# One addition of GpSimd put ahead of the scaling, in the second and last step of a unit

## The chip, the cores and the metric

The kernel runs on one core of a Trainium2 chip. TensorE multiplies matrices into PSUM, VectorE and ScalarE work on PSUM and SBUF, GpSimd on SBUF alone, and SyncE issues the DMAs. Each engine runs its own list of instructions in order, and semaphores tie the lists together. The metric is the device time of one execution in microseconds (us): 1555.14 us for the kernel before, the median of 3 runs (1553.92 to 1557.78).

## The reference, cut to what matters

The program is a macaron block over `x` of 8 sequences of 512 tokens with 128 features: half a feed-forward part, an attention part, and half a feed-forward part again. The "feed-forward" part is itself a small transformer of two layers with local attention, and it is here that the change lies:

```python
h = shift_token(x)
q, k, v = jnp.split(h @ wqkv, 3, axis=-1)      # 8 heads of 64
q = l2norm(q) * qs
k = l2norm(k) * ksc
q, k = rotary_xpos(q, k)       # k * cos / scale + rotate_half(k) * sin / scale
o = local_attention(q, k, v)   # windows of 64, softmax over 128 keys
x = x + o @ wo
# token shift, layer norm, a gated MLP, residual
...
x = x + 0.5 * ffn(layernorm(x))
x = x + attn(layernorm(x))
x = x + 0.5 * ffn(layernorm(x))
```

The rotation is linear, so the kernel rotates q and k first and divides by their norms afterwards.

## The kernel before, in words

**Units, steps, tiles.** A unit is one sequence in one layer: 2 layers by 8 sequences give 16 units in each of the two feed-forward halves (f = 0 and f = 1), with the attention part between them. A unit has four steps s = 0 to 3, and each step takes in one tile of 128 tokens. The work is software-pipelined. In step s, tile s gets its projections and rotation; tile s-2 (two steps back, across the unit's boundary) gets its scores and softmax; tile s-3 is multiplied by v and projected. The MLP of the unit two back is spread over the four steps.

**Copies of the code.** `pipeline` writes out units 0, 1 and 15 of a half by themselves, then a loop over units 2 to 9 and a second loop over units 10 to 14, then the drain. So there are two loop copies of the same unit: copy 1 runs 8 units and copy 2 runs 5 units in each half. Ahead of copy 2 GpSimd also splits the second layer's MLP weights (L1439).

**The way of q and k.** TensorE makes q, k and v in PSUM (L752). VectorE's `turned(n)` (n = 1 is k, n = 0 is q) multiplies the bank by the cosines into `t1` (L1148) and its halves swapped by the sines into `rot` (L1151), and raises `t_ready[n]`. GpSimd's `add(n)` (L1348) adds the two into `rot` and raises `added[n]`; `t1` and `rot` are on SBUF. ScalarE squares q and k, VectorE sums the squares (L1189). In steps 1 and 3 VectorE bounds the sums of two tiles (L1161, a small SBUF to SBUF instruction), ScalarE takes the inverse root by a logarithm and an exponential (L985, L987), and VectorE refines it in three small instructions, of which the last (L1170) raises `norm_step`. GpSimd then scales q and k of a tile with these norms (L1357) and raises `rot_ready`. In step s it scales the tile of the step above, s-1. TensorE turns the scaled tile (L759) in the step after that: k first, then q.

**Norms come in pairs.** The scaling of tile 0 (in step 1) waits for the norms that VectorE finishes late in step 1, and that of tile 2 (in step 3) for those it finishes late in step 3. The scalings of tile 1 (in step 2) and tile 3 (in step 0 of the next unit) use norms that are there already.

**GpSimd's list, step by step.** The scaling of tile s-1; `add(1)` of tile s; in step 0 four small instructions for a layer norm (L1364 to L1369), which wait for VectorE's means and variances (`mv`, L1224); the softmax probabilities of tile s-2 times their inverse sums (L1375, two instructions), which wait for VectorE's reciprocals `rs` (L1246); `add(0)` of tile s; and one addition to `Y` at the end of step 1 (L1384, a bias) and of step 3 (L1389, the residual of the MLP). The instructions behind a wait stay in line.

**Who waits for what.** VectorE's `turned(n)` of the next step waits for `added[n]`, since it overwrites `t1`. TensorE waits for `rot_ready` before it turns, and for `pn_done` (L1375) before it turns the probabilities one step later (L766). SyncE waits for `y_final` (L1389) before it fetches the rows of a later unit.

Of the kernel before, what the change touches and what calls it, by code (L numbers as in the profile page):

```python
# [117 lines left out]
def build(nc, t, out):  # L118
    with ExitStack() as ctx:  # L119
# [153 lines left out]
        def slot(u):  # L273
            return bass.ds(u % YSLOTS, 1)
# [5 lines left out]
        def pipeline(eng, body, after={}):  # L280


            nothing = lambda: None
            body(0, True, False, False)
            after.get(0, nothing)()
            body(1, True, True, False)
            after.get(1, nothing)()
            with eng.Fori(2, SEQS + 2) as i:
                body(i, True, True, True)
            after.get(SEQS + 1, nothing)()  # L290
            with eng.Fori(SEQS + 2, UNITS - 1) as i:
                body(i, True, True, True)
            body(UNITS - 1, True, True, True)
            body(UNITS, False, True, True)
            body(UNITS + 1, False, False, True)
# [44 lines left out]
        def norm_base(f, i):  # L340

            return 2 * LN_OPS + (UNITS * f + i) * LN_BODY
# [992 lines left out]
        @block.gpsimd  # L1335
        def _(pool):
            def body(f, i, U0, U1, U2):
                unit = UNITS * f + i
                g0 = TILES * unit
                for s in range(TILES):  # L1340
                    gA, gS_ = g0 + s, g0 + s - 2
                    qs, sc = (U0 if s >= 2 else U1), (U0 if s >= 1 else U1)
                    ts, tn = (s - 2) % TILES, (s - 1) % TILES

                    def add(n):

                        pool.wait_ge(t_ready[n], 2 * gA + 2)
                        nc.gpsimd.tensor_tensor(rot[:, s, n, :], t1[:, n, :, :].rearrange("p h d -> p (h d)"), rot[:, s, n, :],  # L1348
                                                ALU.add).then_inc(added[n], 1)

                    if sc:

                        pool.wait_ge(norm_step, PAIR_OPS * (2 * unit + (0, 1, 1, 2)[s]))
                        for n in range(2):
                            pool.wait_ge(added[n], gA)
                        both = rot[:, tn, :, :].rearrange("p n (h d) -> p (n h) d", h=HEADS)
                        nc.gpsimd.tensor_tensor(both, both, rn[:, tn // 2, (tn % 2) * 2 * HEADS:(tn % 2 + 1) * 2 * HEADS]  # L1357
                                                .unsqueeze(2).to_broadcast([P, 2 * HEADS, DH]), ALU.mult).then_inc(rot_ready, 1)
                    if U0:
                        add(1)  # L1360
                    if s == 0 and U2:

                        pool.wait_ge(ln_step, norm_base(f, i - 2) + LN_BODY)
                        nc.gpsimd.tensor_tensor(var[:, :], mv[:, :, 1], epsilon[:, :], ALU.add).then_inc(rstd_ready, 1)  # L1364
                        nc.gpsimd.tensor_tensor(mean[:, :], mv[:, :, 0], minus_one[:, :], ALU.mult).then_inc(rstd_ready, 1)  # L1365
                        pool.wait_ge(rstd_ready, 4 * (unit - 2) + 2)
                        nc.gpsimd.tensor_tensor(rstd[:, :], var[:, :], minus_half[:, :], ALU.pow).then_inc(rstd_ready, 1)  # L1367
                        pool.wait_ge(rstd_ready, 4 * (unit - 2) + 3)
                        nc.gpsimd.tensor_tensor(shift[:, :], mean[:, :], rstd[:, :], ALU.mult).then_inc(rstd_ready, 1)  # L1369
                    if qs:  # L1370

                        pool.wait_ge(rs_ready, gS_ + 1)
                        for b in range(2):
                            p4 = pr[:, ts % 2, 4 * b:4 * b + 4, :]
                            nc.gpsimd.tensor_tensor(p4, p4, rs[:, 4 * b:4 * b + 4].unsqueeze(2).to_broadcast([P, 4, P]),  # L1375
                                                    ALU.mult).then_inc(pn_done, 1)
                    if U0:
                        add(0)
                    if s == 1 and U2:

                        pool.wait_ge(h2_in, SHIFTED * (unit - 1))
                        y = Y[:, bass.ds(((i - 2) % YSLOTS) * TILES, TILES), :]
                        bias = b2[:, bass.ds((i - 2) // SEQS, 1), :].rearrange("p a d -> p (a d)")
                        nc.gpsimd.tensor_tensor(y, y, bias.unsqueeze(1).to_broadcast([P, TILES, D]), ALU.add).then_inc(b2_added, 1)  # L1384
                    if s == 3 and U2:

                        pool.wait_ge(ff_evac, unit)
                        pool.wait_ge(b2_added, unit - 1)  # L1388
                        nc.gpsimd.tensor_tensor(Y4[:, slot(i - 2 + SEQS), :].rearrange("p a n -> p (a n)"), ff[:, :],  # L1389
                                                Y4[:, slot(i - 2), :].rearrange("p a n -> p (a n)"), ALU.add).then_inc(y_final, 1)  # L1390

            def split(l):

                pool.wait_ge(w_hi, l + 1)
                nc.gpsimd.tensor_tensor(wqkv_lo[:, l, :], wqkv_in[:, l, :], wqkv_hi[:, l, :].bitcast(F32), ALU.subtract).then_inc(w_lo, 1)

            def after_first():
                for l in range(1, DEPTH):
                    split(l)
                pool.wait_ge(tables_set, SETS)  # L1400

            def middle_norms():

                done = [0]

                def step(out, a, b, op, after=None):
                    if after is not None:
                        pool.wait_ge(pool_norm, after)
                    nc.gpsimd.tensor_tensor(out, a, b, op).then_inc(pool_norm, 1)
                    done[0] += 1  # L1410
                    return done[0]

                for kind, seqs in ((0, range(SEQS - 1, SEQS)), (1, range(SEQS)), (2, range(SEQS))):
                    for j in seqs:
                        cols4 = slice(j * TILES, (j + 1) * TILES)
                        v, ra, rb, sh = varA[:, cols4], rstdA[:, cols4], rstdB[:, cols4], shiftA[:, cols4]
                        d = tmpA[:, 0, cols4]
                        pool.wait_ge(moments, TILES * ((0 if kind == 0 else SEQS * (kind - 1) + j + 1) + 1))
                        k = step(v, mvA[:, cols4, 1], (epsilon, tiny, epsilon)[kind][:, :], ALU.add)
                        k = step(ra, v, minus_half[:, :], ALU.pow, k)  # L1420
                        if kind != 1:
                            n = step(sh, mvA[:, cols4, 0], minus_one[:, :], ALU.mult)
                            n = step(sh, sh, ra, ALU.mult, n)
                        if kind == 0:
                            k = step(d, ra, ra, ALU.mult)
                            k = step(d, d, mvA[:, cols4, 1], ALU.mult, k)
                            k = step(d, d, tiny[:, :], ALU.add, k)
                            k = step(rb, d, minus_half[:, :], ALU.pow, k)
                            k = step(rb, rb, ra, ALU.mult, k)
                        pool.wait_ge(pool_norm, done[0])  # L1430
                        pool.sem_inc(norms[kind], 1)

            split(0)
            pool.wait_ge(tables_set, EARLY_SETS)
            pool.wait_ge(zeros_set, ZEROS)
            def mlp_weights(f, layer):

                pool.wait_ge(w1_hi_set, DEPTH * f + layer + 1)
                nc.gpsimd.tensor_tensor(w1_lo[:, :], w1all[:, layer, :], w1_hi[:, :].bitcast(F32), ALU.subtract).then_inc(w1_lo_set, 1)  # L1439

            for f in range(2):
                pipeline(pool, lambda i, *parts: body(f, i, *parts),
                         {**({0: after_first} if f == 0 else {}), 1: lambda: mlp_weights(f, 0), SEQS + 1: lambda: mlp_weights(f, 1)})
                if f == 0:
                    middle_norms()
# [46 lines left out]
```

## Time and profile before

| what | value |
|---|---|
| median of 3 runs | 1555.14 us |
| the profiled execution | 1556.52 us |
| its span, first to last instruction | 1554.7 us |
| busy: PE | 1376.0 us, 89% |
| busy: ACT | 1158.7 us, 75% |
| busy: DVE | 1105.5 us, 71% |
| busy: POOL | 986.8 us, 63% |
| mean granted clock of TensorE | 0.974 |

PE is TensorE, ACT is ScalarE, DVE is VectorE, POOL is GpSimd. Busy time is the time in which an engine had an instruction of its own running, and its share is an average over a start, two pipelined halves with an attention part between them, and the drains. The profiled execution took 1.8 us more than its span, before the first instruction and behind the last. A loop unit lasts some 40 us, so a step is about 10 us.

### The profile page before, as it was taken

How to read it: one execution, taken by the hardware profiler on the slowest of the kernel's cores; microseconds unless marked ns; L12 is line 12 of the kernel's file. 1: busy time of each engine (PE TensorE's matmuls, PEld its weight loads, DVE VectorE, ACT ScalarE, POOL GpSimd, SP SyncE). 2: the span in 40 equal slices, each digit the busy share in tenths (PEclk: the TensorE clock that was granted, in tenths of full speed). 3: DMA queues.
4: the chain of work that ended last, by engine and by line, in shares of the span. 5: the costliest groups of instructions: out<-in, count | busy, mean ns of one | idle time of the engine just before them, and what ended most of it. 6: DMA issues, size and time to landing. Idle time of an engine off the chain costs nothing. (4 is left out here: it accounts for less than half of the span.)

```text
span 1554.7 us, 43007 instructions
## 1 busy us (share of the span) xinstructions
PE 1376.0 (89%) x15320; PEld 1124.0 (72%) x15320; DVE 1105.5 (71%) x2362; ACT 1158.7 (75%) x3590; POOL 986.8 (63%) x899
## 2 busy tenths in 40 slices
PE   3679999999999999985879779999999999999985
PEld 2558777777777777774857567777777777787774
DVE  6857777777777777766745567777777777777763
ACT  2588888888888888862445588888888888888872
POOL 2566777777777777752102467777777777777772
PEclk9799999999999999997999899999999999999998
DMA  5011111111111111100000111111111111111111
GB/s 209 21 32 29 37 34 37 37 37 37 37 38 38 37 37 37 31 18 5 1 1 1 31 32 39 38 37 37 36 31 37 37 38 38 37 37 37 31 22 61
DMA packets 89687, 56.39 MB, mean 36 GB/s; under 512 B 72720, under 2 KB 72848, under 8 KB 89488
## 3 DMA queue, kind: packets, MB, share of 16 engines
q1 hardware_dynamic: 88410, 55.16, 15.4%
q8 instruction: 43, 0.70, 0.2%
q10 hardware_dynamic: 1206, 0.29, 0.1%
q14 instruction: 28, 0.23, 0.1%
HBM read 7.21 MB, written 2.10 MB: 6 GB/s over the span
## 5 line engine op out<-in xcount | busy, mean ns | idle before, releaser
L1357 POOL TENSOR_TENSOR rot<-rot,rn 128x1024 f32<-128x1024 f32 x128 | 243.5, 1902 | 290.7 <-DVE rn L1170 284.0
L994 ACT ACTIVATE pr<-ps,nmax 128x128 f32<-128x128 f32 x1024 | 360.8, 378 | 14.5 <-DVE nmax L1195 14.5
L1348 POOL TENSOR_TENSOR rot<-t,rot 128x512 f32<-128x512 f32 x256 | 327.6, 1280 | 16.6 <-DVE rot L1151 16.6
L1375 POOL TENSOR_TENSOR pr<-pr,rs 128x512 f32<-128x512 f32 x256 | 261.6, 1043 | 63.9 <-DVE rs L1246 63.9
L1148 DVE TENSOR_TENSOR t<-ps,ropeL 128x512 f32<-128x512 f32 x256 | 175.3, 685 | 101.2 <-ACT sq L1001 86.4
L994 ACT ACTIVATION_READ_ACCUMULATOR pr<-ps,nmax 128x1 f32 x1024 | 223.6, 218 | 0.0
L752 PE MATMUL ps<-wqkv_hi,hT_hi 128*128 (+1 forms) x384 | 176.0, 458 | 27.3 <-DVE rot L1151 13.6
L1195 DVE TENSOR_REDUCE nmax<-ps 128x8 f32<-128x1024 f32 x128 | 156.5, 1223 | 40.4 <-PE ps L832 37.1
L1151 DVE TENSOR_TENSOR rot<-ps,ropeL 128x512 f32<-128x512 f32 x256 | 174.2, 680 | 0.0
L759 PE MATMUL ps<-ids,rot 128*128 128x128 f32 x1024 | 143.4, 279 | 33.5 <-POOL rot L1357 32.3
L759 PEld LDWEIGHTS ps<-ids,rot 128*128 128x128 f32 x1024 | 120.6, 143 | 62.1 <-POOL rot L1357 47.2
L832 PE MATMUL ps<-kT,qT 64*64 64x128 f32 x4096 | 139.7, 274 | 21.6 <-ACT qT L1009 21.6
L752 PE MATMUL ps<-wqkv_hi,hT_lo 128*128 (+1 forms) x384 | 155.1, 404 | 0.0
L1189 DVE TENSOR_REDUCE ss<-sq 128x16 f32<-128x1024 f32 x128 | 154.8, 1209 | 0.0
L752 PE MATMUL ps<-wqkv_lo,hT_hi 128*128 (+1 forms) x384 | 154.5, 402 | 0.0
L766 PE MATMUL ps<-ids,pr 128*128 128x128 f32 x1024 | 146.2, 280 | 5.0 <-POOL pr L1375 4.9
L889 PE MATMUL ps<-pT,Vm 128*64 128x64 f32 x2048 | 133.5, 228 | 17.8 <-DVE pT L1175 13.3
L832 PEld LDWEIGHTS ps<-kT,qT 64*64 64x64 f32 x4096 | 115.7, 133 | 41.2 <-issue 35.8
L1132 DVE SCALAR_TENSOR_TENSOR yT<-ps,cols,gS 128x512 f32<-128x512 f32 (+1 forms) x96 | 71.4, 745 | 97.6 <-PE ps L741 55.2
L862 PE MATMUL ps<-wo,oT 128*128 (+1 forms) x1024 | 136.2, 276 | 2.1 <-DVE hT_lo L1255 2.1
L766 PEld LDWEIGHTS ps<-ids,pr 128*128 128x128 f32 x1024 | 111.7, 141 | 32.9 <-issue 20.4
L889 PEld LDWEIGHTS ps<-pT,Vm 128*64 128x64 f32 x2048 | 108.3, 137 | 36.9 <-issue 29.7
(172 smaller groups left out, 3042.6 us busy)
## 6 DMA issues: line engine op xcount, KB each, us to landing
Vm<-Vs SPq DMA_DIRECT2D x224, 128.0 KB, 2.3
yst<-Y SPq DMA_DIRECT2D x32, 128.0 KB
h<-Y SPq DMA_DIRECT2D x30, 128.0 KB
yst<-Y SPq DMA_DIRECT2D x32, 112.0 KB
h<-Y SPq DMA_DIRECT2D x32, 112.0 KB
out<-X SPq DMA_DIRECT2D x8, 256.0 KB, 2.0
Y<-in_wqkv SPq DMA_DIRECT2D x2, 768.0 KB, 7.1
X<-in_x SPq DMA_DIRECT2D x1, 1536.0 KB, 6.8
```

The costliest lines, as they stand in the source:

```text
L752: mm = nc.tensor.matmul((bQ, bK, bV)[n], h[:, s * P:(s + 1) * P], w[:, layer, n * INNER:(n + 1) * INNER].rearrange("p a n -> p (a n)"), st ...
L759: mm = nc.tensor.transpose(bT[n][:, c * P:(c + 1) * P], rot[:, ts, n, c * P:(c + 1) * P], eye[:, :])
L766: mm = nc.tensor.transpose(bT[b][:, n * P:(n + 1) * P], pr[:, tp % 2, 4 * b + n, :], eye[:, :])
L832: mm = nc.tensor.matmul(bS[h][toks, pair * P:(pair + 1) * P], qT[head, pair, toks], kT[head, pair, ts * P + w * WINDOW:ts * P + w * WINDOW ...
L889: mm = nc.tensor.matmul(bT[0][head, pair * P + w * WINDOW:pair * P + (w + 1) * WINDOW], (Vs if w else Vm)[:, tp, pair * P + h * DH:pair * ...
L994: e = nc.scalar.activation(pr[:, ts % 2, b, :], bS[h][:, pair * P:(pair + 1) * P], ACT.Exp, bias=nmax[:, 4 * h + pair:4 * h + pair + 1], a ...
L1148: nc.vector.tensor_tensor(t1[:, n, :, :], bank.rearrange("p (h d) -> p h d", h=HEADS), cosines.unsqueeze(1).to_broadcast([P, HEADS, DH]), ...
L1151: nc.vector.tensor_tensor(rot[:, s, n, :].rearrange("p (h c d) -> p h c d", h=HEADS, c=2), bank.rearrange("p (h c d) -> p h c d", h=HEADS, ...
L1195: nc.vector.tensor_reduce(nmax[:, :], bS2, AX.X, ALU.max, negate=True).then_inc(nmax_ready, 1)
L1348: nc.gpsimd.tensor_tensor(rot[:, s, n, :], t1[:, n, :, :].rearrange("p h d -> p (h d)"), rot[:, s, n, :], ALU.add).then_inc(added[n], 1)
L1357: nc.gpsimd.tensor_tensor(both, both, rn[:, tn // 2, (tn % 2) * 2 * HEADS:(tn % 2 + 1) * 2 * HEADS] .unsqueeze(2).to_broadcast([P, 2 * HEA ...
L1375: nc.gpsimd.tensor_tensor(p4, p4, rs[:, 4 * b:4 * b + 4].unsqueeze(2).to_broadcast([P, 4, P]), ALU.mult).then_inc(pn_done, 1)
```

## The change

In steps 1 and 3 (`s % 2`), GpSimd runs `add(1)`, the addition for k of the step's own tile, in front of the scaling of the tile of the step above. In steps 0 and 2 the order stays. No instruction is added or taken away, and the lists of the other engines are the same.

```diff
--- before.py
+++ after.py
@@ -1348,6 +1348,8 @@
                         nc.gpsimd.tensor_tensor(rot[:, s, n, :], t1[:, n, :, :].rearrange("p h d -> p (h d)"), rot[:, s, n, :],
                                                 ALU.add).then_inc(added[n], 1)
 
+                    if U0 and s % 2:
+                        add(1)
                     if sc:
 
                         pool.wait_ge(norm_step, PAIR_OPS * (2 * unit + (0, 1, 1, 2)[s]))
@@ -1356,7 +1358,7 @@
                         both = rot[:, tn, :, :].rearrange("p n (h d) -> p (n h) d", h=HEADS)
                         nc.gpsimd.tensor_tensor(both, both, rn[:, tn // 2, (tn % 2) * 2 * HEADS:(tn % 2 + 1) * 2 * HEADS]
                                                 .unsqueeze(2).to_broadcast([P, 2 * HEADS, DH]), ALU.mult).then_inc(rot_ready, 1)
-                    if U0:
+                    if U0 and s % 2 == 0:
                         add(1)
                     if s == 0 and U2:
 
```

## Rows read from the trace of the kernel before

**Rows 1.** The page, span and busy time of the first engine.

```profile
span 1554.7 us, 43007 instructions
...
PE 1376.0 (89%) x15320; PEld 1124.0 (72%) x15320; DVE 1105.5 (71%) x2362; ACT 1158.7 (75%) x3590; POOL 986.8 (63%) x899
```

**Rows 2.** Costliest group of GpSimd: busy us, mean ns | idle us before, releaser.

```profile
L1357 POOL TENSOR_TENSOR rot<-rot,rn 128x1024 f32<-128x1024 f32 x128 | 243.5, 1902 | 290.7 <-DVE rn L1170 284.0
```

**Rows 3.** Waits, whole span: waiter, releaser, us in total, times, longest.

```profile
PE ps L759 <- POOL rot L1357: 32.3, 34, 1.6
...
DVE t L1148 <- POOL rot L1348: 12.8, 5, 3.3
```

**Rows 4.** GpSimd's timeline, a unit of copy 1: start, duration, idle before.

```profile
365.70 1.27 POOL L1348 TENSOR_TENSOR rot<-t,rot 128x512 f32<-128x512 f32 x1
372.09 1.90 POOL L1357 TENSOR_TENSOR rot<-rot,rn 128x1024 f32<-128x1024 f32 x1 [5.13 <-DVE rn L1170]
373.95 1.28 POOL L1348 TENSOR_TENSOR rot<-t,rot 128x512 f32<-128x512 f32 x1
375.19 2.04 POOL L1375 TENSOR_TENSOR pr<-pr,rs 128x512 f32<-128x512 f32 x2
...
385.96 1.28 POOL L1348 TENSOR_TENSOR rot<-t,rot 128x512 f32<-128x512 f32 x1
390.96 1.90 POOL L1357 TENSOR_TENSOR rot<-rot,rn 128x1024 f32<-128x1024 f32 x1 [3.73 <-DVE rn L1170]
...
394.06 2.05 POOL L1375 TENSOR_TENSOR pr<-pr,rs 128x512 f32<-128x512 f32 x2
...
402.12 0.20 POOL L1364 TENSOR_TENSOR var<-mv,epsilon 128x4 f32<-128x4 f32 x1 [0.45 <-DVE mv L1224]
```

**Rows 5.** VectorE's timeline, the same unit.

```profile
363.95 0.68 DVE L1151 TENSOR_TENSOR rot<-ps,ropeL 128x512 f32<-128x512 f32 x1
...
365.79 1.21 DVE L1161 TENSOR_SCALAR ss<-ss 128x32 f32<-128x32 f32 x1
366.92 1.21 DVE L1195 TENSOR_REDUCE nmax<-ps 128x8 f32<-128x1024 f32 x1
...
387.21 0.18 DVE L1161 TENSOR_SCALAR ss<-ss 128x32 f32<-128x32 f32 x1
387.77 1.23 DVE L1195 TENSOR_REDUCE nmax<-ps 128x8 f32<-128x1024 f32 x1 [0.38 <-PE ps L832]
...
393.50 0.20 DVE L1246 RECIPROCAL rs<-sums 128x8 f32<-128x8 f32 x1 [0.77 <-ACT pr L994]
...
405.89 1.21 DVE L1161 TENSOR_SCALAR ss<-ss 128x32 f32<-128x32 f32 x1
```

**Rows 6.** TensorE's timeline, the same unit, and one instruction of unit 10.

```profile
374.05 0.66 PE L759 MATMUL ps<-ids,rot 128*128 128x128 f32 x4 [0.94 <-POOL rot L1357]
...
378.43 0.66 PE L766 MATMUL ps<-ids,pr 128*128 128x128 f32 x4
...
394.87 1.03 PE L759 MATMUL ps<-ids,rot 128*128 128x128 f32 x8
...
446.86 0.66 PE L766 MATMUL ps<-ids,pr 128*128 128x128 f32 x4 [0.20 <-POOL pr L1375]
```

**Rows 7.** ScalarE's timeline, step 3 of the same unit.

```profile
391.48 0.59 ACT L1047 COPY ff<-ps 128x512 f32<-128x512 f32 x1 [0.74 <-PE ps L777]
```

**Rows 8.** VectorE and GpSimd, step 1 of units of copy 2.

```profile
565.79 0.18 DVE L1161 TENSOR_SCALAR ss<-ss 128x32 f32<-128x32 f32 x1
565.81 1.29 POOL L1348 TENSOR_TENSOR rot<-t,rot 128x512 f32<-128x512 f32 x1
605.62 0.18 DVE L1161 TENSOR_SCALAR ss<-ss 128x32 f32<-128x32 f32 x1
```

**Rows 9.** GpSimd and VectorE behind unit 0 of the first half.

```profile
60.44 3.42 POOL L1395 TENSOR_TENSOR wqkv_lo<-Y,wqkv_hi 128x1536 fp32r<-128x1536 f32 x1
60.45 3.45 DVE L314 TENSOR_SCALAR meanA<-tmpA 128x24 f32<-128x24 f32 x1
```

## The prediction

> **What bounds the kernel now.** I read the page first: TensorE is busy in 1376.0 of 1554.7 us, GpSimd in 986.8 [rows 1]. The reader is to see that an engine with a third of its time idle does not hold the end by its amount of work, so what matters is what each of its idle stretches waits for. The group of the scaling says that: 284.0 of its 290.7 us of idle time end with VectorE's last norm instruction, L1170 [rows 2]. This is the time into which the change puts an addition of 1.28 us. Next the table of waits, read from the other side, for who waits for GpSimd: TensorE waits 32.3 us for scaled tiles, 34 times, and VectorE 12.8 us for an addition, but in only 5 places [rows 3]. Last the timelines of one unit of copy 1. From one L1161 of step 1 to the next (365.79 and 405.89) it takes 40.10 us [rows 5]; in copy 2 (565.79 to 605.62) it takes 39.83 [rows 8]. In the unit, TensorE's one wait for GpSimd is 0.94 us, in step 2, at the turning of tile 0 (374.05) [rows 6]. That tile's scaling began at 372.09, after GpSimd had stood idle for 5.13 us until L1170 [rows 4]. So the wait is VectorE's and not GpSimd's: the order of GpSimd's list does not set it.
>
> **The change, part by part.** It moves 2 additions in each of 32 units, 64 of 256. None is added or removed.
>
> *The addition itself.* In step 1 its inputs are there when L1151 ends, at 363.95 + 0.68 = 364.63 [rows 5]. GpSimd finishes the work of step 0 at 365.70 + 1.27 = 366.97 [rows 4]. The moved wait for `t_ready` is therefore already met. It would put the scaling behind it in line, but costs nothing here. The addition runs from about 366.9 to 368.2, and the scaling still starts at 372.09, since L1170 releases it. The same holds in step 3: addition from 385.96 + 1.24 = 387.20 to 388.48, scaling at 390.96 [rows 4]. (1.24 is the distance from the addition at 373.95 to the next instruction at 375.19; it is a little less than the duration.) Cost on the path: 0. Should this cover go, it is 1.28 us on each of 64 scalings.
>
> *What comes earlier in step 1.* The probabilities started at 375.19 and can start at 373.95, 1.24 us earlier, and so do `add(0)`, the bias and the scaling of tile 1 behind them. TensorE takes these probabilities at 378.43, with no wait, when they had been done since 375.19 + 2.04 = 377.23 [rows 4, 6]. It takes tile 1 one step later, and the only wait for a scaled tile in this unit is the one of 0.94 us in step 2. Gain on the path: 0. GpSimd has the 1.24 us as more idle time ahead of step 2's probabilities, which wait for `rs`.
>
> *What comes earlier in step 3.* The scaling ends at 390.96 + 1.90 = 392.86, but the probabilities then need `rs`, done at 393.50 + 0.20 = 393.70 [rows 4, 5]. They start some 0.06 later, at 393.76 and not 394.06: 0.3 us earlier, not 1.24. All that follows up to step 0 moves by these 0.3, and there GpSimd waits 0.45 us for `mv` already (402.12) [rows 4]. It will wait 0.75 and go on at the same moment. Gain: 0. What is late next is in both cases VectorE (`rs`, `mv`).
>
> *Units where GpSimd is on the path.* In unit 10 of each half the weight split comes in between, GpSimd is late, and TensorE waits 0.20 us for probabilities (446.86) [rows 6]. The 0.3 us gained in the step 3 before it takes this wait away: 2 x 0.2 = 0.4 us.
>
> *Starts of the halves.* VectorE's 5 waits for an addition, 12.8 us [rows 3], lie in units 0 and 1 and at the first loop unit, and the earlier `add(1)` takes them away nearly whole. Above, their gain is 12.8; below, 0, where the next instruction waits for TensorE or ScalarE anyway. The nearest row for that is a wait of `nmax` for TensorE's scores, which is there in a loop unit too (387.77, 0.38 us) [rows 5]: VectorE is early in its squares and rotations and then stands at the scores, and these hang on the turned tile, not on the addition. I take 0. Behind unit 0 GpSimd's list is on the path once: the split L1395 of 3.42 us holds up VectorE's L314 for 3.45 us [rows 9], in a chain that ends in the rotary tables. GpSimd reaches the split up to 1.24 us earlier, less what VectorE itself comes late by (below). Between 0 and 1.24 I take 0.4.
>
> *The shared resource.* L1161 normally takes 0.18 us (387.21), and 1.21 us where a GpSimd instruction began just ahead of it (365.79 against 365.70) [rows 4, 5]. It then ends 0.03 us behind that instruction: 367.00 against 366.97. Where it began 0.02 ahead, as in copy 2 (565.79 against 565.81), it took 0.18 [rows 8]. So one of the two waits for the other's end, and the first one goes first. The change puts an addition beside L1161 in step 3: at 387.20 against 387.21 in copy 1, a dead heat. If L1161 loses, it ends at 388.51 and not at 387.39, 1.12 us late. The next instruction, `nmax`, follows a held-up L1161 1.13 us after its start (365.79, 366.92) [rows 5]: at 388.34 to 388.44 and not at 387.77, so 0.57 to 0.67 late. ScalarE's exponentials are late by as much at most. They lead to L1047, ahead of which ScalarE stood idle for 0.74 us waiting for TensorE [rows 7], so they fit; `rs` behind them keeps its time. The scaling of tile 2 moves from 390.96 to about 391.6 and ends at 393.5, and TensorE turns it at 394.87 [rows 4, 6]. Cost if L1161 loses: between 0 and 1.12 us a unit, and I take 0, since the cover is 0.74 against 0.67. At the starts I count nothing more for it.
>
> The Trainium skill ("SBUF — State Buffer", section "Who interferes with whom") says that VectorE and GpSimd share a port pair under an exclusive lock: whichever of the two starts first holds it for its whole instruction and the other blocks, but only for certain VectorE instructions, `tensor_scalar` in a two-port mode and those with two SBUF inputs among them. L1161's 0.18 and 1.21 us agree. This rule speaks against the change, which fills the quiet time in which L1161 of step 3 ran; what it would cost by the rule is the third rival below.
>
> **Sum.** -0.4 (unit 10, twice) - 0.4 (first start) = -0.8 us. The profiled execution took 1556.52 us, its span 1554.7 and 1.8 around it, and it is 1.4 us above the median of the runs, 1555.14. 1556.52 - 0.8 = 1555.7; on the median, 1554.3 us.
>
> **The rivals.**
>
> *1, faster: TensorE's wait was GpSimd's after all.* For it: GpSimd is named in all of the 32.3 us [rows 3]. Then they go, 1554.3 - 32 = 1522 us. Against it: the 5.13 us of idle time ahead of that scaling [rows 4]. Chance 0.04.
>
> *2, faster: copy 1 goes over to the pace of copy 2.* In step 1, L1161 is 0.09 us behind an addition in copy 1 and loses; in copy 2 it is 0.02 ahead and wins [rows 4, 5, 8]. A shift of 0.11 us would free it, 40.10 - 39.83 = 0.27 us a unit, 16 units: 4.3, so 1550.0 us. Against it: GpSimd's place in step 0 is set by `mv` and does not move. Chance 0.07.
>
> *3, slower: the addition holds up L1161 in step 3, and the path feels it.* It happens where the addition starts ahead of L1161, and decides from the point where `nmax` is more than 0.74 us late [rows 7]. By the unit's rate for the hold-up in step 1, 0.27 us, over the 16 units of copy 1: 4.3, so 1558.6 us; with all 1.12 us on the path, 17.9, so 1572 us. For it: the dead heat at 387.20. Against it: the idle times of step 3 [rows 5, 7]. Chance 0.11, half of it above 1559.8.
>
> *4, slower within the measurement: copy 2 loses its 0.02 us in step 1.* 10 units by 0.27 is 2.7, so 1557.0 us. Chance 0.07.
>
> *5, the change doesn't do what it says*, because `t_ready` comes too late to use the idle time: 1555.1 us. Against it: 364.63 against 366.97. Chance 0.02.
>
> **How the numbers follow.** The forecast keeps 0.69. A measurement of this kernel tells a change from none at about 0.3%, 4.7 us, so at 1550.5 and 1559.8 us. Faster by more: rival 1 and half of rival 2, 0.08. Slower by more: half of rival 3 (0.055) and 0.02 for a start that loses where I counted 0, some 0.08. The rest, 0.84, is no change. The range takes in rivals 2, 4, 5 and the lower price of rival 3: 1550.0 to 1559.0 us.
>
> **What would show it.** In the profile after: the idle time ahead of the scaling falls from 290.7 by nearly 64 x 1.24 = 79 us, and that ahead of the probabilities in steps 2 and 3 and ahead of L1364 grows. TensorE's 32.3 us at L759 stay. The distances between the L1161 of step 1 stay at 40.1 and 39.8. VectorE's 12.8 us for L1348 shrink. The L1161 of step 3 in copy 1 shows either 0.18 or about 1.3 us, with the same distance between units: if that distance grows with it, rival 3 was right. A shift of the L1161 of step 1 against `add(0)` would make the prediction wrong in either direction.

## The result, and the profile after

The kernel after takes 1550.47 us (median of 20 runs, 1546.4 to 1554.48), the kernel before 1555.5 us beside it (20 runs). The ratio is 0.9973, with a 95% interval of 0.9964 to 0.9981: a gain of 0.27%, some 4.2 us (3.0 to 5.6). (The medians lie 5.0 us apart; I go by the ratio and its interval.) I had forecast 0.8 us. The time lies inside the range, but the gain is five times the sum that I made for it, and most of it came in a place where I had put down nothing. That the range held is luck: its lower end came from the second rival, which did not happen.

The profiled execution took 1550.49 us, its span 1548.7. Lines of the code below the moved call are two further down: the scaling is L1359, the probabilities L1377, the first small instruction of the layer norm L1366. The page, span, busy time and the groups of the scaling and of the probabilities (busy us, mean ns | idle us before, releaser):

```profile
span 1548.7 us, 42955 instructions
...
PE 1378.3 (89%) x15320; PEld 1127.3 (73%) x15320; DVE 1122.7 (72%) x2362; ACT 1160.1 (75%) x3590; POOL 988.2 (64%) x899
...
L1359 POOL TENSOR_TENSOR rot<-rot,rn 128x1024 f32<-128x1024 f32 x128 | 243.6, 1903 | 209.2 <-DVE rn L1170 202.3
...
L1377 POOL TENSOR_TENSOR pr<-pr,rs 128x512 f32<-128x512 f32 x256 | 261.7, 1043 | 124.6 <-DVE rs L1246 124.6
```

The idle time ahead of the scaling fell from 290.7 [rows 2] to 209.2 us, by 81.5. The work of each engine is much what it was [rows 1]. VectorE's 17 us more are covered by the instruction L1161: its 64 rows add up to 51.7 us, against 28.9 before, and 18.6 us of the difference lie in step 3 (below). The waits of the whole span (waiter, releaser, us in total, times, longest):

```profile
POOL rot L1359 <- DVE rn L1170: 202.3, 64, 5.4
POOL pr L1377 <- DVE rs L1246: 124.6, 64, 6.1
...
PE ps L759 <- POOL rot L1359: 28.3, 34, 1.7
ACT logs L985 <- DVE ss L1161: 27.3, 24, 6.0
```

TensorE's 32.3 us for scaled tiles [rows 3] are 28.3 now, again in 34 places: 0.12 us less in each on average. VectorE's 12.8 us for an addition are gone altogether. One unit of copy 1, GpSimd (start, duration, idle before):

```profile
359.00 0.20 POOL L1366 TENSOR_TENSOR var<-mv,epsilon 128x4 f32<-128x4 f32 x1 [0.72 <-DVE mv L1224]
...
362.67 2.49 POOL L1348 TENSOR_TENSOR rot<-t,rot 128x512 f32<-128x512 f32 x2
368.93 1.90 POOL L1359 TENSOR_TENSOR rot<-rot,rn 128x1024 f32<-128x1024 f32 x1 [3.76 <-DVE rn L1170]
370.79 2.04 POOL L1377 TENSOR_TENSOR pr<-pr,rs 128x512 f32<-128x512 f32 x2
...
382.80 2.51 POOL L1348 TENSOR_TENSOR rot<-t,rot 128x512 f32<-128x512 f32 x2
388.31 1.90 POOL L1359 TENSOR_TENSOR rot<-rot,rn 128x1024 f32<-128x1024 f32 x1 [3.00 <-DVE rn L1170]
390.62 2.04 POOL L1377 TENSOR_TENSOR pr<-pr,rs 128x512 f32<-128x512 f32 x2 [0.41 <-DVE rs L1246]
```

VectorE, the same unit of the kernel after:

```profile
362.77 1.21 DVE L1161 TENSOR_SCALAR ss<-ss 128x32 f32<-128x32 f32 x1
...
368.66 0.19 DVE L1170 SCALAR_TENSOR_TENSOR rn<-rtmp,rn 128x32 f32<-128x32 f32 x1
...
384.05 1.30 DVE L1161 TENSOR_SCALAR ss<-ss 128x32 f32<-128x32 f32 x1
385.27 1.21 DVE L1195 TENSOR_REDUCE nmax<-ps 128x8 f32<-128x1024 f32 x1
...
388.03 0.19 DVE L1170 SCALAR_TENSOR_TENSOR rn<-rtmp,rn 128x32 f32<-128x32 f32 x1
390.34 0.20 DVE L1246 RECIPROCAL rs<-sums 128x8 f32<-128x8 f32 x1 [0.63 <-ACT pr L994]
...
408.60 0.19 DVE L1170 SCALAR_TENSOR_TENSOR rn<-rtmp,rn 128x32 f32<-128x32 f32 x1
```

And VectorE's L1170 in the same unit of the kernel before, and in the next:

```profile
371.68 0.19 DVE L1170 SCALAR_TENSOR_TENSOR rn<-rtmp,rn 128x32 f32<-128x32 f32 x1
...
411.78 0.19 DVE L1170 SCALAR_TENSOR_TENSOR rn<-rtmp,rn 128x32 f32<-128x32 f32 x1
```

Two distances are to be read here. From one L1170 of step 1 to the next it is 411.78 - 371.68 = 40.10 us before and 408.60 - 368.66 = 39.94 after: this unit is 0.16 us shorter (0.13 in the mean, below). And from the end of L1170 to the scaling that waits for it: 372.09 [rows 4] - 371.87 = 0.22 us before, 368.93 - 368.85 = 0.08 us after. I call this second distance the lag. It fell by 0.14 us in step 1 and in step 3 of every loop unit, and TensorE's wait at the turning of tile 0 fell with it, from 0.94 [rows 6] to 0.82:

```profile
370.89 0.66 PE L759 MATMUL ps<-ids,rot 128*128 128x128 f32 x4 [0.82 <-POOL rot L1359]
```

What lies in the lag stands in the rows of GpSimd's sequencer (POOLq), taken by line of the code in a short stretch around the scaling (count, shortest/middle/longest ns, first and last start). In the kernel before, L1355, from 371 to 373 us:

```profile
L1355 POOLq ALU_OP  x2: 32/32/32, 371.9 to 372.6; - x2
L1355 POOLq EVENT_SEMAPHORE  x1: 17/17/17, 372.0 to 372.0; - x1
```

And in the kernel after, L1357 and L1355, from 361 to 365 us:

```profile
L1357 POOLq EVENT_SEMAPHORE  x1: 2247/2247/2247, 361.7 to 361.7; - x1
...
L1355 POOLq FUSED_REGOPS  x1: 37/37/37, 361.7 to 361.7; - x1
```

In the kernel before the sequencer comes to the wait for the norms first. When they are there, at 371.87, it goes through a register instruction at 371.9 and an event at 372.0, both of the wait for the additions (L1355), and then the scaling starts at 372.09. (The other ALU_OP of the first row, at 372.6, belongs to the scaling of step 2.) In the kernel after the register instruction and the event are done with at 361.7 to 364.0, while the additions run, and nothing but the scaling stands behind the norms.

The code of the kernel after still writes the wait for the norms first (L1355), so the order of the lines does not decide this. By the semaphores that the trace names for each row, the wait for the norms hangs in the loop units of the kernel before on that register instruction between the two waits, and in steps 1 and 3 of the kernel after on the scaling itself, with no register instruction between. In the units written out by themselves it hangs on the scaling in the kernel before already, and the lag is 0.08 us there. Why the move takes the register instruction away no run tests. The Trainium skill ("Perfetto Trace Analysis", section "Identifying Dependency Chains") says that an instruction which waits on several engines may have event instructions with the other conditions put in front of it; these rows agree, and the experiments below show what their place costs.

### The profile page after: what moved, and what is told of

It reads as the page before. It is cut to its first block and busy times, and to the rows that moved or that the text cites. A ratio compares the mean times of both kernels' runs of the same rounds, so it can differ in the third digit from the quotient of the medians.

```text
span 1548.7 us, 42955 instructions
## 1 busy us (share of the span) xinstructions
PE 1378.3 (89%) x15320; PEld 1127.3 (73%) x15320; DVE 1122.7 (72%) x2362; ACT 1160.1 (75%) x3590; POOL 988.2 (64%) x899
## 5 line engine op out<-in xcount | busy, mean ns | idle before, releaser
L1359 POOL TENSOR_TENSOR rot<-rot,rn 128x1024 f32<-128x1024 f32 x128 | 243.6, 1903 | 209.2 <-DVE rn L1170 202.3
L1377 POOL TENSOR_TENSOR pr<-pr,rs 128x512 f32<-128x512 f32 x256 | 261.7, 1043 | 124.6 <-DVE rs L1246 124.6
L759 PE MATMUL ps<-ids,rot 128*128 128x128 f32 x1024 | 143.5, 279 | 29.5 <-POOL rot L1359 28.3
L766 PE MATMUL ps<-ids,pr 128*128 128x128 f32 x1024 | 146.9, 282 | 4.3 <-POOL pr L1377 4.3
L766 PEld LDWEIGHTS ps<-ids,pr 128*128 128x128 f32 x1024 | 112.7, 142 | 32.1 <-issue 21.0
```

The costliest lines, as they stand in the source:

```text
L759: mm = nc.tensor.transpose(bT[n][:, c * P:(c + 1) * P], rot[:, ts, n, c * P:(c + 1) * P], eye[:, :])
L766: mm = nc.tensor.transpose(bT[b][:, n * P:(n + 1) * P], pr[:, tp % 2, 4 * b + n, :], eye[:, :])
```

## The experiments

One theory is that the gain is this lag, and has nothing to do with when the additions run. The rival is that the earlier additions make it, by what they let start earlier. The table gives for each kernel the lag in steps 1 and 3 of the loop units, the mean distance from L1170 of step 1 to the next one in copy 1 (without the first distance of each half, 40.0 to 40.3 us with L1161) and in copy 2, and from unit 9 to unit 10, across the weight split. In copy 2 there are two values: one where L1161 of step 1 is held up behind an addition (1.32 us), one where it runs freely (0.18).

| kernel | lag, steps 1 / 3 | copy 1 | copy 2, held up / free | unit 9 to 10 | ratio to before, 95% |
|---|---|---|---|---|---|
| before, three profiles | 0.22 / 0.22 | 40.09 to 40.10 | 40.03 / 39.83 | 40.17 | 0.9999 (0.9988 to 1.0009) |
| after, two profiles | 0.08 / 0.08 | 39.95 to 39.98 | 39.90 / 39.83 | 39.77 to 39.80 | 0.9973 (0.9964 to 0.9981) |
| waits reordered alone | 0.08 / 0.08 | 39.98 | 39.90 / - | 39.92 | 0.9979 (0.9969 to 0.9989) |
| step 1 alone | 0.08 / 0.22 | 39.98 | 39.90 / 39.85 | 40.03 | 0.9980 (0.9971 to 0.9990) |
| step 3 alone | 0.22 / 0.08 | 40.11 | 40.03 / 39.83 | 39.90 | 0.9990 (0.9977 to 1.0002) |
| after, lag put back | 0.26 / 0.26 | 40.14 | 40.07 / 39.85 | 39.97 | 1.000 (0.999 to 1.001) |
| after, no L1161, longer logarithm | 0.08 / 0.08 | 40.03 | - / 39.96 | 40.19 | 0.9982 (0.9970 to 0.9993) |
| before, no L1161, longer logarithm | 0.22 / 0.22 | 40.02 | - / 39.96 | 40.42 | 0.9986 (0.9977 to 0.9995) |
| after, no L1161 | 0.08 / 0.08 | 39.90 | - / 39.83 | 40.04 | 0.9956 (0.9943 to 0.9970) |
| before, no L1161 | 0.22 / 0.22 | 39.90 | - / 39.83 | 40.31 | 0.9971 (0.9959 to 0.9982) |

**The waits reordered, nothing moved.** The kernel before, in which the scaling waits for the two additions first and for the norms last:

```diff
-                        pool.wait_ge(norm_step, PAIR_OPS * (2 * unit + (0, 1, 1, 2)[s]))
                         for n in range(2):
                             pool.wait_ge(added[n], gA)
+                        pool.wait_ge(norm_step, PAIR_OPS * (2 * unit + (0, 1, 1, 2)[s]))
```

> The kernel before with its order of additions as it was; only the waits ahead of the scaling are written in another order, the two for the additions first and the one for the norms last. Theory 1 (the list of waits): the changed kernel is faster because its scaling starts 0.09 us behind the last norm instruction and no longer 0.22, since nothing is left to be done behind the wait for the norms. Then this kernel has it too: lag 0.09 in steps 1 and 3, units of copy 1 at 39.95 and not 40.09 us, copy 2 at 39.83, about 2.2 us less in all, ratio about 0.9985; L1161 of step 3 stays at 0.18 us. Theory 2 (the addition out of the way): the gain comes from probabilities and additions 1.24 us earlier. Then this kernel is as before: 40.09, ratio 1.000.

It took 1551.88 us. L1170, and the scaling that follows it, in this kernel:

```profile
371.04 0.19 DVE L1170 SCALAR_TENSOR_TENSOR rn<-rtmp,rn 128x32 f32<-128x32 f32 x1
...
411.00 0.19 DVE L1170 SCALAR_TENSOR_TENSOR rn<-rtmp,rn 128x32 f32<-128x32 f32 x1
```

```profile
371.31 1.90 POOL L1357 TENSOR_TENSOR rot<-rot,rn 128x1024 f32<-128x1024 f32 x1 [4.98 <-DVE rn L1170]
```

The lag is 371.31 - 371.23 = 0.08 us and the unit 39.96, with every addition where it was: GpSimd still idles 4.98 us ahead of the scaling. The order of two waits alone gives most of the gain. In the units written out by themselves the same edit did the opposite: there the wait for the norms now stands in an event ahead of the scaling, and the lag went from 0.08 to 0.17 us.

**The move in one of the two steps.** In the first kernel the condition is `s == 1`, in the second `s == 3`:

```diff
-                    if U0 and s % 2:
+                    if U0 and s == 1:
                         add(1)
...
-                    if U0 and s % 2 == 0:
+                    if U0 and s != 1:
                         add(1)
```

> The addition goes ahead of the scaling in step 1 alone. Theory 1: TensorE's one wait for a scaled tile is that of step 2, for the tile scaled in step 1, so the whole gain of a loop unit is here: copy 1 at 39.95, ratio about 0.998, L1161 of step 3 at 0.18 us. If the hold-up of L1161 in step 3 cost the changed kernel anything, these units are shorter than its 39.95. Theory 2: about half the gain, 40.02.

> The addition goes ahead of the scaling in step 3 alone. Theory 1: the scaling of tile 2 starts sooner behind its norms but nobody waits for that tile, so copy 1 stays at 40.09, with L1161 of step 3 held up to about 1.3 us at no cost; only unit 10 of each half gains some 0.25 us, ratio about 0.9997. Theory 2: about half the gain, 40.02. Rival 3 of the prediction (the hold-up is on the path): units longer than 40.09, up to 41.2.

They took 1552.62 and 1552.82 us, and the intervals of their ratios overlap, so the times alone do not tell the two steps apart; the distances do. The lag falls in the step that is changed and in no other. In copy 1 the 0.13 us come from step 1 alone (39.98 against 40.11): it is tile 0, scaled in step 1, for which TensorE stands still. What step 3 gives lies at unit 10: 40.17 to 39.90. And in the kernel with step 3 alone L1161 of step 3 is held up (1.29 us) while copy 1 stays at 40.11, within 0.02 us of before: that hold-up costs next to nothing.

**The lag put back.** The kernel after, its norms waited for last, with two increments of an unused semaphore between this wait and the scaling, in steps 1 and 3:

```diff
+                        pool.wait_ge(norm_step, PAIR_OPS * (2 * unit + (0, 1, 1, 2)[s]))
+                        if U0 and s % 2:
+                            pool.sem_inc(lag, 1)
+                            pool.sem_inc(lag, 1)
```

> The changed kernel with two increments of an unused semaphore between the wait for the norms and the scaling, in steps 1 and 3. Theory 1: the lag behind the last norm instruction grows again from 0.09 to about 0.2 us, and copy 1 goes back to about 40.05 to 40.1, though the additions are where the change puts them; ratio about 0.9995. Theory 2: the additions are as early as in the changed kernel, so 39.95 and ratio 0.9973.

It took 1555.39 us, as the kernel before. VectorE's last norm instruction, which is L1171 here, and the scaling:

```profile
368.36 0.19 DVE L1171 SCALAR_TENSOR_TENSOR rn<-rtmp,rn 128x32 f32<-128x32 f32 x1
...
408.49 0.19 DVE L1171 SCALAR_TENSOR_TENSOR rn<-rtmp,rn 128x32 f32<-128x32 f32 x1
```

```profile
368.81 1.90 POOL L1363 TENSOR_TENSOR rot<-rot,rn 128x1024 f32<-128x1024 f32 x1 [3.93 <-DVE rn L1171]
```

With a lag of 368.81 - 368.55 = 0.26 us the unit takes 40.13, though all additions run early. The three lags lie on a line: in copy 1 39.95, 40.09 and 40.14 us are 39.87 us and the lag, to 0.01 us, and in the held-up units of copy 2 39.90, 40.03 and 40.07 are 39.81 and the lag. Where L1161 runs freely in copy 2, 39.83 to 39.85 us do not follow the lag at all. So the theory of the lag holds, the rival falls in the loop units of copies 1 and 2, and a new question stands: the lag counts only in units in which L1161 of step 1 is held up.

**L1161 taken away.** To see this, ScalarE's logarithm took over the scale and the small constant, on the kernel after and on the kernel before:

```diff
-                        act.wait_ge(norm_step, PAIR_OPS * p + 1)
-                        nc.scalar.activation(logs[:, :], ss[:, pair, :], ACT.Ln).then_inc(log_done, 1)
+                        act.wait_ge(ss_done, gA + 1)
+                        nc.scalar.activation(logs[:, :], ss[:, pair, :], ACT.Ln, bias=least[:, :], scale=SS_SCALE).then_inc(log_done, 1)
...
-                    if s % 2 and U0:
-                        bounded_sums()
```

> The kernel after, with VectorE's instruction L1161 taken out in all steps: ScalarE's logarithm takes the scale and the small constant itself (the constant is now added to the sum of squares and not used as its lower bound), and starts when the sums are done. GpSimd's list is the one of the kernel after. Theory H (the hold-up of L1161 behind an addition costs the path something in step 1, 0.07 us a unit with the norms' wait last, and nothing in step 3): the units of copy 1 go from 39.95 to 39.83-39.89 us, those of copy 2 from 39.85 to 39.83, some 1 to 2 us less than the kernel after in all, ratio to the kernel before 0.996-0.997. Rival theory F (the hold-up is free in both steps, since L1170 is set by VectorE's own list): copy 1 stays at 39.95, ratio 0.997. The distance from the end of L1170 to the scaling stays at 0.08 us in both.

> The kernel before, with the same edit: L1161 taken out in all steps, its work done by ScalarE's logarithm. GpSimd's list is the one of the kernel before, so that the distance from the end of L1170 to the scaling stays at 0.22 us. Theory H (the hold-up costs the path some 0.1 to 0.25 us a unit in step 1 of copy 1, as the held-up units of copy 2 in the one-step runs suggest): copy 1 goes from 40.09 to 39.85-39.99, copy 2 stays at 39.83, 2 to 4 us less than before in all, ratio 0.9975-0.999. Rival theory F (it is free, and the difference of the two copies comes from elsewhere): copy 1 stays at 40.09, ratio 1.000.

They took 1552.68 and 1553.22 us. Neither theory had this: with L1161 gone the units are alike for both lags, 40.03 and 40.02 us, but copy 2 is longer than with it, 39.96 against 39.83. The logarithm itself takes longer in this form, 0.33 us (middle of 64) against 0.24, and I took it that this had made ScalarE the bound. So the edit was made again with the logarithm as it was. Nothing takes the place of L1161:

```diff
-SS_SCALE = float(2 ** 18)
+SS_SCALE = 1.0
...
-                        act.wait_ge(norm_step, PAIR_OPS * p + 1)
+                        act.wait_ge(ss_done, 2 * p + 2)
                         nc.scalar.activation(logs[:, :], ss[:, pair, :], ACT.Ln).then_inc(log_done, 1)
...
-                    if s % 2 and U0:
-                        bounded_sums()
```

> The kernel after, with L1161 taken out in all steps and nothing put in its place: the power of two by which it scales the sums is set to 1 here and in the tables of the rotation, and its lower bound is left out. ScalarE's logarithm is the one of the kernel after (0.25 us; with scale and constant it took 0.34). Theory S (the units of 40.03 and 39.96 us without L1161 came from the logarithm, 0.09 us longer on a path that goes through ScalarE; the hold-up has a price in step 1): copy 1 at 39.80-39.90 and copy 2 at 39.80-39.87 us, ratio to the kernel before 0.995-0.9965. Rival theory F (the hold-up is free, and the two copies differ by something else): copy 1 stays at 39.95 or above, copy 2 at 39.83-39.96, ratio 0.997-0.998.

> The kernel before, with the same edit. The distance from the end of L1170 to the scaling stays at 0.22 us. Theory S: copy 1 goes from 40.09 to 39.80-39.95 us, copy 2 stays at 39.80-39.87, ratio to the kernel before 0.9965-0.998; if the distance of 0.22 us still costs where the hold-up is gone, it comes out above the same edit on the kernel after by up to 0.14 us a unit. Rival theory F: copy 1 stays at 40.09, ratio 1.000.

They took 1547.16 and 1549.55 us. VectorE of the kernel before without L1161, where the last norm instruction is L1165 and `nmax` L1188:

```profile
361.46 1.21 DVE L1184 TENSOR_REDUCE ss<-sq 128x16 f32<-128x1024 f32 x1
362.89 1.22 DVE L1188 TENSOR_REDUCE nmax<-ps 128x8 f32<-128x1024 f32 x1 [0.23 <-PE ps L832]
364.03 1.28 DVE L1170 COPY pT<-ps 128x512 f32<-128x512 f32 x2
365.82 0.69 DVE L1198 TENSOR_TENSOR h2T_lo<-ps,h2T_hi 128x512 fp32r<-128x512 f32 x1 [0.51 <-ACT h2T_hi L1035]
...
368.26 0.19 DVE L1165 SCALAR_TENSOR_TENSOR rn<-rtmp,rn 128x32 f32<-128x32 f32 x1
...
408.16 0.19 DVE L1165 SCALAR_TENSOR_TENSOR rn<-rtmp,rn 128x32 f32<-128x32 f32 x1
```

The unit takes 39.90 us with a lag of 0.22 and with one of 0.08. The 2.4 us between the two kernels are not in the loop units: by one profile of each, 3.1 us lie between unit 0 and unit 1 of the first half, where executions of one program differ by 2 (below), and 0.5 in unit 10. In step 1 VectorE now waits 0.23 and 0.51 us for others. In the kernel before these stretches are filled: L1161 at 365.79, `nmax` at 366.92 [rows 5], and VectorE's rows behind them without an idle time ahead of any:

```profile
368.06 1.27 DVE L1175 COPY pT<-ps 128x512 f32<-128x512 f32 x2
369.25 0.68 DVE L1205 TENSOR_TENSOR h2T_lo<-ps,h2T_hi 128x512 fp32r<-128x512 f32 x1
369.85 0.28 DVE L1180 TENSOR_TENSOR Y<-ps,Y 128x128 f32 x1
...
371.24 0.17 DVE L1166 TENSOR_TENSOR rtmp<-rn 128x32 f32<-128x32 f32 x1
```

So I read the path in copy 1 in this way: an addition holds up L1161 by about a microsecond, this makes VectorE's list of step 1 the bound, the list ends in L1170, and the scaling and TensorE's turning follow with the lag. The hold-up cost 40.09 - 39.90 = 0.19 us a unit with the lag of 0.22, and 39.95 - 39.90 = 0.05 with 0.08. These differences also hold the 0.18 us of L1161 itself; copy 2 has the hold-up without that, in kernels that keep L1161: 40.03 - 39.83 = 0.20 with the lag of 0.22, 39.90 - 39.83 = 0.07 with 0.08. That the way from the turning back to VectorE's next step 1 closes the circle is argued from these distances; no row shows it. What sets the 39.90 us, and why copy 2 without L1161 is at 39.83, stays open.

**The same programs once more.** By the loop units alone the first four kernels should come out about 2 us above what they measured. Was my profile of the kernel before a typical one?

> The kernel before, unchanged, as one of the kernels to be compared: what a comparison makes of no change. By the loop units alone the kernels with changed waits or order should come out some 2 us above what was measured; theory N: this rest is scatter of the start, which takes about 32.5 or about 36 us up to the first L1170 of a pair by when the weights land (the split L1395 starting beside L336 or behind it). Then the ratio here is 1.000 within 0.001, and a new profile of this same program may show either start. Rival theory P: the start belongs to the program, the kernel before always has the long one; then its profile shows 35.6 us again. In both the units stay at 40.09 and 39.83 us.

> The kernel before once more, for a third profile of it. Theory N: first L1170 of a pair at 32.5 or 35.6 us, not always the same; theory P: 35.6 us. Units 40.09 and 39.83 us.

> The kernel after once more, for a second profile of it. Theory N: first L1170 of a pair at 32.5 or 35.6 us; theory P: 32.5 us. Units of copy 1 at 39.95 us, the first unit of copy 2 at 39.77, and the distance from the end of L1170 to the scaling 0.08 us, as in its first profile.

The kernel before against itself gave 0.9999. Its second profile, VectorE in copy 2:

```profile
567.98 1.33 DVE L1161 TENSOR_SCALAR ss<-ss 128x32 f32<-128x32 f32 x1
573.98 0.19 DVE L1170 SCALAR_TENSOR_TENSOR rn<-rtmp,rn 128x32 f32<-128x32 f32 x1
...
614.01 0.19 DVE L1170 SCALAR_TENSOR_TENSOR rn<-rtmp,rn 128x32 f32<-128x32 f32 x1
```

And GpSimd at that place:

```profile
567.99 1.28 POOL L1348 TENSOR_TENSOR rot<-t,rot 128x512 f32<-128x512 f32 x1
```

The same program whose copy 2 ran at 39.83 us with a free L1161 [rows 8] runs here at 40.03, with L1161 held up. Of the ten L1161 of step 1 in the units 11 to 15 of both halves, none was held up in the first profile of the kernel before, nine in the second and four in the third; after, four and eight. That is a part of what was missing: the profile that I had shows copy 2 at its best. The expectation that copy 2 would stand at 39.83 us was a miss.

The start scatters as well, whatever the kernel. VectorE and GpSimd in the first profile of the kernel before:

```profile
7.63 4.21 DVE L336 TENSOR_SCALAR Y<-X,mean,rstd 128x128 f32<-128x128 f32 x4
...
7.80 3.46 POOL L1395 TENSOR_TENSOR wqkv_lo<-Y,wqkv_hi 128x1536 fp32r<-128x1536 f32 x1 [7.35 <-ACT wqkv_hi L1095]
```

And in its third:

```profile
7.75 1.12 DVE L336 TENSOR_SCALAR Y<-X,mean,rstd 128x128 f32<-128x128 f32 x4
...
9.65 3.42 POOL L1395 TENSOR_TENSOR wqkv_lo<-Y,wqkv_hi 128x1536 fp32r<-128x1536 f32 x1 [9.21 <-ACT wqkv_hi L1095]
```

Where the split begins beside L336, L336 takes 4.21 us and not 1.12, and the first L1170 comes at 35.6 us and not at some 32.5. The kernel before showed 35.6, 35.6 and 32.7, the kernel after 32.5 twice; but the kernels with the waits reordered and with the longer logarithm after also showed the long start. So 3.2 of the 6.0 us between the two profiled spans say nothing of the change.

## Why the prediction missed the size

**The step that failed: "the scaling still starts at 372.09, since L1170 releases it".** I took the 0.22 us behind L1170's end as a given. 0.14 us of them were the sequencer's register instruction and event behind the norms' wait, and the move takes these away; the sum had no term for them. The sentence ahead of it, that GpSimd's order does not set TensorE's wait of 0.94 us, was right for the additions and wrong for these 0.14. By the means of the profiles: copy 1 1.8 us in 14 distances (0.13 in most, 40.10 to 39.97); unit 10 twice 0.39 (40.17 to 39.78), 0.8; copy 2 0.3, with a scatter of 2 between executions; the first units of the second half 0.4. That is 3.3 us, of which my sum had 0.4 (unit 10). From the first L1170 to the end it is 1519.1 us before (mean of three) and 1515.9 after (mean of two), 3.2 us. The measured 4.2 (3.0 to 5.6) agrees; up to a microsecond of it is not assigned to a place.

**What came earlier in step 1, in step 3.** In step 1 the probabilities start 370.79 - 368.66 = 2.13 us behind L1170, and 375.19 - 371.68 = 3.51 before: 1.24 of the order and 0.14 of the lag. In step 3 they now wait 0.41 us for `rs`, as forecast, and at `mv` GpSimd waits 0.72 us where I had said 0.75. These gains were rightly put at nothing: the kernel with the waits reordered has none of them, and its units of copy 1 are at most 0.03 us longer than those of the kernel after.

**Unit 10.** I had 0.2 us a half. It came to 0.39, of which 0.25 came with the waits reordered (40.17 to 39.92) and 0.15 with the earlier addition (39.92 to 39.77). For these 0.15 the mechanism is the one that I described, and TensorE's 0.20 us at L766 are gone.

**The starts.** VectorE's 12.8 us are gone, and that they were worth little is borne out so far as the scatter lets one say it: from unit 0 to unit 1 it was 52.8, 54.6 and 52.5 us before, 53.4 twice after. The 0.4 us for the split there can't be seen in this.

**The shared resource.** The dead heat of step 3 was lost: the pair of additions starts at 382.80, L1161 at 384.05 takes 1.30 us, against 0.18 [rows 5], and ends with them. `nmax` is some 0.5 us later against L1170 than before, ScalarE's logarithm waits 0.98 us for L1161, and yet the copy L1047, ahead of which I had found 0.74 us to spare [rows 7], is not late. ScalarE in step 3 of the kernel after:

```profile
385.38 0.23 ACT L985 ACTIVATE logs<-ss 128x32 f32<-128x32 f32 x1 [0.98 <-DVE ss L1161]
...
388.32 0.59 ACT L1047 COPY ff<-ps 128x512 f32<-128x512 f32 x1 [0.30 <-PE ps L777]
```

It starts 388.32 - 368.66 = 19.66 us behind L1170, against 391.48 - 371.68 = 19.80. The cover held, and the price of 0 was right. The rule of the Trainium skill ("SBUF — State Buffer", section "Who interferes with whom") that the first one holds the port and the other waits for its end agrees with these 1.30 us. Which one is first can't be read off the starts to the last hundredths: at 567.98 against 567.99 L1161's row is ahead, and it waited.

**The rivals.** The first (TensorE's wait was GpSimd's after all) holds for 4.0 of the 32.3 us, and not by the place of the additions. The second gave 1550.0 us, which is where the time came out, but not by its way: L1161 of step 1 in copy 1 is held up as before, 1.21 us. The third happened in its first half, the hold-up, and not in its second: the path does not feel it. The fourth happens in the kernel before already, from one execution to the next; I took one execution's 0.02 us for a property of the program, and with it the 0.27 us between the copies, of which 0.19 are the hold-up and 0.07 are there without it (39.90 and 39.83). The fifth did not come.

## What to carry to other kernels

Read the distance between the end of the instruction that releases a waiting engine and its start, and look at what the sequencer still has to do in it: on a path that repeats, a tenth of a microsecond in each unit is worth as much as a whole instruction in one place. See to it that the wait that is met last hangs on the waiting instruction itself, with nothing behind it, and look for it in the sequencer's rows and not in the order of the lines: the same reordering lowered the lag in the loop units, which gave 0.2%, and raised it in the units written out by themselves. And where a profile shows two engines that meet within some hundredths of a microsecond, take a second execution before calling the order a fact.

The lowest time of this study is that of the kernel after without L1161, 1547.16 us (1546.22 to 1548.13) in 5 runs, with the kernel before at 1553.62 beside it. It leaves out the lower bound of the sums and their scale by a power of two, and its ratio's interval overlaps with that of the kernel after.

## What the runs showed of the hardware

In GpSimd's list a register instruction that carries the wait for the norms, and an event behind it, cost 0.14 us ahead of the scaling (lag 0.22 against 0.08); two increments of a semaphore in their place cost 0.18 us (0.26), an event that carries the wait 0.09 (0.17). The race of VectorE's L1161 with an addition of GpSimd falls one way or the other in executions of the same program, with 0.2 us a unit hanging on it at a lag of 0.22 us and 0.07 at 0.08. ScalarE's logarithm over 128x32 took 0.33 us with a scale and a constant from SBUF, and 0.24 without, and the loop units of the kernels with the longer one were 0.13 us longer (40.03 against 39.90, 39.96 against 39.83).
